# One product pair for q and k per chunk, behind the next chunk's transposes; x loaded in four parts; half of the first norms on VectorE

## What was changed

x comes in four transfers, and the moments start with each of them. W1 W2 and W3 stand side by side in one weight array, so that one pair of products per chunk gives q on partitions 0 to 63 and k on 64 to 127; two duplicate weight loads go. Since the doubled rows are no longer in PSUM, the high part of k is written by two operations and the low part too. The normed tiles of chunks 1 and 3 are written by VectorE in two operations each, those of chunks 0 and 2 by ScalarE. In the first step the products of chunk c-1 stand behind the transposes of chunk c, each chunk in a bank of its own; the second step's chunks have a bank each too.

```diff
-            sp.dma_start(r3[:, :, 0:D], x_d...).then_inc(s_x, 16)
+            for c in range(NCH):
+                sp.dma_start(r3[:, 4 * c:4 * c + 4, 0:D], x_d[c * CH:(c + 1) * CH, :]...).then_inc(s_x[c], 16)
             loads = [(ident[:, :], ident_d), (w1t[:, :], w1t_d),
-                     (w22[:, 0:DA], w2_d), (w22[:, DA:2 * DA], w2_d),
-                     (w33[:, :, 0:DA], ...), (w33[:, :, DA:2 * DA], ...),
+                     (w2[:, :], w2_d),
+                     (wqk[:, :, DA:2 * DA], w3_d.rearrange("(k p) n -> p k n", p=P)),
...
             def qk_high(s, n, psum):
-                for b, dst in ((0, qs), (1, kh)):
-                    act.wait_ge(s_qp[b], NCH * s + n + 1)
-                    act.activation(dst[:, cols], psum[b], ACT.Copy, scale=SQK).then_inc(s_qh[b], 1)
+                act.wait_ge(s_qp, NCH * s + n + 1)
+                act.activation(qs[0:DA, cols], psum[0:DA, :], ACT.Copy, scale=SQK).then_inc(s_qh[0], 1)
+                act.activation(kh[0:DA, cols], psum[DA:P, :], ACT.Copy, scale=SQK)
+                act.activation(kh[DA:P, cols], psum[DA:P, :], ACT.Copy, scale=SQK).then_inc(s_qh[1], 1)
...
-            act.wait_ge(s_x, 16)
+            for c in range(NCH):
+                act.wait_ge(s_x[c], 16)
             act.wait_ge(s_w12p, 1)
-            act.activation(w12[:, :, :], pS[:, 0:KD * P], ACT.Copy).then_inc(s_w12, 1)
+            act.activation(wqk[:, :, 0:DA], pS[:, 0:KD * DA]..., ACT.Copy).then_inc(s_w12, 1)
             act.wait_ge(s_nrm, 1)
-            normed(0, xc, r3, s_xc)
-            for n in range(NCH):
-                qk_high(0, n, banks[n % 2])
+            relus(xc, r3, s_xc[0], 0)
+            xt_copies(0, 0)
+            relus(xc, r3, s_xc[0], 2)
+            xt_copies(0, 1)
+            qk_high(0, 0, qk_banks[0][0])
+            xt_copies(0, 2)
+            qk_high(0, 1, qk_banks[0][1])
+            xt_copies(0, 3)
+            qk_high(0, 2, qk_banks[0][2])
+            qk_high(0, 3, qk_banks[0][3])
...
-            dve.wait_ge(s_x, 16)
-            moments(r3, 0, NT)
+            moments(r3, 0, NT, s_x)     # waits for a part ahead of every fourth tile
             invert_std(0, 0, NT)
             dve.nop().then_inc(s_nrm, 1)
+            for c in (1, 3):
+                for t in range(4 * c, 4 * c + 4):
+                    ins = dve.tensor_scalar(xc[:, t, 0:D], r3[:, t, 0:D], mv[:, t, 0:1], 0.0, ALU.subtract, ALU.max)
+                link(ins)
+                for t in range(4 * c, 4 * c + 4):
+                    dve.tensor_scalar(xc[:, t, 0:D], xc[:, t, 0:D], rstd[:, t:t + 1], None, ALU.mult).then_inc(s_xc[1], 1)
             def qk_low(s, n, psum):
-                dve.scalar_tensor_tensor(qs[DA:P, cols], psum[0][DA:P, :], SQK, qs[DA:P, cols], ...)
+                dve.scalar_tensor_tensor(qs[DA:P, cols], psum[0:DA, :], SQK, qs[0:DA, cols], ...)
                 dve.wait_ge(s_qh[1], NCH * s + n + 1)
-                dve.scalar_tensor_tensor(kl[:, cols], psum[1], SQK, kh[:, cols], ...).then_inc(s_qe[1], 1)
+                for h in range(2):
+                    ins = dve.scalar_tensor_tensor(kl[h * DA:(h + 1) * DA, cols], psum[DA:P, :], SQK, kh[DA:P, cols], ...)
+                ins.then_inc(s_qe[1], 1)
...
             def qk(s, n, psum):
-                for b, wt in ((0, w12), (1, w33)):
-                    for k in range(KD):
-                        ins = mm(psum[b], wt[:, k, :], xt[:, k, n * CH:(n + 1) * CH], k, KD)
-                    ins.then_inc(s_qp[b], 1)
+                for k in range(KD):
+                    ins = mm(psum, wqk[:, k, :], xt[:, k, n * CH:(n + 1) * CH], k, KD)
+                ins.then_inc(s_qp, 1)
...
-            for c in range(NCH):
-                x_transposes(0, c, xc, s_xc)
             pe.wait_ge(s_w12, 1)
-            for n in range(NCH):
-                for k in range(KD):
-                    pe.wait_ge(s_te[k], n + 1)
-                if n >= 2:
-                    for b in range(2):
-                        pe.wait_ge(s_qe[b], n - 1)
-                qk(0, n, banks[n % 2])
+            for c in range(NCH + 1):
+                if c < NCH:
+                    x_transposes(0, c, xc, s_xc[c % 2], 4 * (c // 2) + 4)
+                if c > 0:
+                    for k in range(KD):
+                        pe.wait_ge(s_te[k], c)
+                    qk(0, c - 1, qk_banks[0][c - 1])
```

More of the change, by code:

```diff
@@ L78, in gnn_block_program @@
         w1t = sb("w1t", [DA, D])
-        w22 = sb("w22", [DA, 2 * DA])
-        w33 = sb("w33", [P, KD, 2 * DA])
-        w12 = sb("w12", [P, KD, 2 * DA])
+        w2 = sb("w2", [DA, DA])
+        wqk = sb("wqk", [P, KD, 2 * DA])
         u12 = sb("u12", [P, 8 * D])
@@ L182, in gnn_block_program @@
         banks = [pT, [pS, pA]]
-        qk_banks = [[pL[:, 0:CH], pL[:, CH:2 * CH]], [pL[:, 2 * CH:3 * CH], pL[:, 3 * CH:4 * CH]]]
+        qk_banks = [[buf[:, n * CH:(n + 1) * CH] for n in range(NCH)] for buf in (pM, pL)]
         g_banks = [pS, pA]
@@ L189, in gnn_block_program @@
         s_l1w = sem("l1_weights_loaded")
-        s_x = sem("x_loaded")
+        s_x = [sem(f"x_loaded{c}") for c in range(NCH)]
         s_xb2 = sem("beta_added_to_x")
@@ L213, in gnn_block_program @@
         s_nrm = sem("norm_ready")
-        s_xc = sem("x_normed")
+        s_xc = [sem("x_normed_by_scalar"), sem("x_normed_by_vector")]
         s_w12p = sem("w12_product")
@@ L218, in gnn_block_program @@
         s_te = [sem("transpose_copied0"), sem("transpose_copied1")]
-        s_qp = [sem("qk_product0"), sem("qk_product1")]
+        s_qp = sem("qk_product")
         s_qe = [sem("qk_split0"), sem("qk_split1")]
@@ L276, in gnn_block_program @@
         xgate = r3
-        WTS = 16 * 14
+        WTS = 16 * 12
         WL1 = 16 * 8
@@ L314, in _ @@
         def _(sp):
-            sp.dma_start(r3[:, :, 0:D], x_d.rearrange("(t p) n -> p t n", p=P)).then_inc(s_x, 16)
+            for c in range(NCH):
+                sp.dma_start(r3[:, 4 * c:4 * c + 4, 0:D], x_d[c * CH:(c + 1) * CH, :].rearrange("(t p) n -> p t n", p=P)).then_inc(s_x[c], 16)
             loads = [(ident[:, :], ident_d), (w1t[:, :], w1t_d),
-                     (w22[:, 0:DA], w2_d), (w22[:, DA:2 * DA], w2_d),
-                     (w33[:, :, 0:DA], w3_d.rearrange("(k p) n -> p k n", p=P)),
-                     (w33[:, :, DA:2 * DA], w3_d.rearrange("(k p) n -> p k n", p=P)),
+                     (w2[:, :], w2_d),
+                     (wqk[:, :, DA:2 * DA], w3_d.rearrange("(k p) n -> p k n", p=P)),
                      (gamma[:, :], gamma_d.partition_broadcast(P)), (beta[:, :], beta_d.partition_broadcast(P))]
@@ L608, in relus @@
                                    scale=rstd[:, t:t + 1]).then_inc(ready, 1)
[L610 to L616, removed]
             act.wait_ge(s_ms, 2 + GEO + EVALS)
             act.activation(xst[:, 0:1], half[:, 0:1], ACT.Exp)
-            act.wait_ge(s_x, 16)
+            for c in range(NCH):
+                act.wait_ge(s_x[c], 16)
             act.wait_ge(s_w12p, 1)
-            act.activation(w12[:, :, :], pS[:, 0:KD * P], ACT.Copy).then_inc(s_w12, 1)
+            act.activation(wqk[:, :, 0:DA], pS[:, 0:KD * DA].rearrange("p (k n) -> p k n", k=KD), ACT.Copy).then_inc(s_w12, 1)
             act.wait_ge(s_nrm, 1)
-            normed(0, xc, r3, s_xc)
-            for n in range(NCH):
-                qk_high(0, n, banks[n % 2])
+            relus(xc, r3, s_xc[0], 0)
[8 more added lines that the diff above has]
+            qk_high(0, 3, qk_banks[0][3])
             for b in range(G4):
@@ L635, in _ @@
                 if u == NT - G4:
-                    qk_high(1, 2, qk_banks[0])
+                    qk_high(1, 2, qk_banks[1][2])
                 if j < NT:
@@ L673, in _ @@
                 if u == NT // 2:
-                    qk_high(1, 0, qk_banks[0])
-                    qk_high(1, 1, qk_banks[1])
+                    qk_high(1, 0, qk_banks[1][0])
+                    qk_high(1, 1, qk_banks[1][1])
             x_scaled(NT - 1)
             x_columns(NT - 1)
-            qk_high(1, 3, qk_banks[1])
+            qk_high(1, 3, qk_banks[1][3])
             xu_copy(NT - 1)
@@ L802, in loop, with moments @@
                     fresh()
-            def moments(src, t0, t1):
+            def moments(src, t0, t1, loaded=None):
                 for t in range(t0, t1):
+                    if loaded and t % 4 == 0:
+                        dve.wait_ge(loaded[t // 4], 16)
                     ins = dve.bn_stats(stats[:, t, :], src[:, t, 0:D])
@@ L836, in qk_low @@
                 dve.wait_ge(s_qh[0], NCH * s + n + 1)
-                dve.scalar_tensor_tensor(qs[DA:P, cols], psum[0][DA:P, :], SQK, qs[DA:P, cols],
+                dve.scalar_tensor_tensor(qs[DA:P, cols], psum[0:DA, :], SQK, qs[0:DA, cols],
                                          ALU.mult, ALU.subtract).then_inc(s_qe[0], 1)
                 dve.wait_ge(s_qh[1], NCH * s + n + 1)
-                dve.scalar_tensor_tensor(kl[:, cols], psum[1], SQK, kh[:, cols],
```

(34 more changed lines are left out.)

## The computation

```python
h = jnp.maximum(_layernorm(x, axis=-1), 0.0)
x = x + _L0_gnn_ref(h, adj, W1, W2, W3, U1, U2, U3, gamma, beta)

def _adj_from_feats(Xa, W1, W2, W3):        # called in each of two steps
    Q = Xa @ W1                             # W1, W3: 256 x 64, W2: 64 x 64
    K = Xa @ W3
    logits = Q @ W2 @ K.T
    ...                                     # keep, per row, the largest weights that sum to 0.9
    return softmax(masked, axis=1)

for s in range(2):
    A = _adj_from_feats(Xa, W1, W2, W3)
    Xf = Rf @ Xf; Xb = Rb @ Xb; Xa = A @ Xa     # Rf, Rb: adjacency, normalised by rows and columns
    Z = Z + (Xf @ U1[s] + Xb @ U2[s] + Xa @ U3[s])
```

## Where the time went without the edit

| what | before |
|---|---|
| median of three runs | 1531.62 us |
| the profiled execution, its own time | 1527.91 us |
| span of its profile | 1525.7 us |
| busy: PE, VectorE, ScalarE, GpSimd | 1155.1, 1222.3, 561.5, 243.5 us |
| chain that ended last, by engine | VectorE 55%, PE 33%, issue 6%, ScalarE 4% |
| x in one transfer of 2048 KB, issue to landing | 8.3 us |
| VectorE's first statistics on the chain, 16 tiles | 5.33 us from 9.08 us |
| PE's wait for all weights, until | 17.3 us |
| granted TensorE clock, 20 to 52 us | 1.00 |

### Its profile

How to read it: one execution, slowest core, us unless ns; L and a number is a source line. 1 busy time by engine, 2 the same in 40 slices (tenths; PEclk the granted TensorE clock), 3 DMA queues, 4 the chain that set the end, 5 groups by cost and what they waited for, 6 DMA issues and landing times.

```text
span 1525.7 us, 13659 instructions
## 1 busy us (share of the span) xinstructions
PE 1155.1 (76%) x4532; PEld 810.4 (53%) x4532; DVE 1222.3 (80%) x1946; ACT 561.5 (37%) x1244; POOL 243.5 (16%) x149
## 2 busy tenths in 40 slices
PE   3788789689874989990688568931980559999998
PEld 2456566568653644440445244511550547888887
DVE  2699878979795089997899989998999881777784
ACT  3455353355221257940556456630110132211110
POOL 0000011120110100211021002000110540543430
PEclk9989899899996999995799879975995789999999
DMA  5023110211100010210011101100020000122211
GB/s 166 1 97 111 70 63 17 73 70 39 63 8 5 14 56 12 92 69 35 0 37 67 35 1 50 55 35 0 28 83 0 26 1 0 60 93 93 90 68 38
DMA packets 22598, 73.22 MB, mean 48 GB/s; under 512 B 2896, under 2 KB 11024, under 8 KB 16368
## 3 DMA queue, kind: packets, MB, share of 16 engines
q1 hardware_dynamic: 16192, 60.86, 11.3%
q10 hardware_dynamic: 4608, 6.29, 1.1%
q0 software_dynamic: 1712, 5.12, 1.0%
HBM read 63.87 MB, written 8.39 MB: 47 GB/s over the span
## 4 chain that ended last, share of the span: by engine, by line
DVE 55%; PE 33%; issue 6%; ACT 4%; DVEq 1%; POOL 1%; DMA 1%; ACTq 0%; POOLq 0%
PE pM L1367 27%; DVE junk L868 16%; DVE low L910 5%; DVE top L912 5%; DVE low L966 4%; DVE nmax L846 3%; PE pL L1367 3%; DVE low L950 2%; PE pM L1477 2%; DVE em L975 1%; DVE em L939 1%; ACT ew L506 1%; DVE low L964 1%; DVE stats L807 1%; DVE junk L968 1%
## 5 line engine op out<-in xcount | busy, mean ns | idle before, releaser
L1477 PE MATMUL pM<-ident,em 128*128 128x128 f32 x448 | 68.2, 303 | 240.7 <-DVE dinv L1161 239.8
L1367 PE MATMUL pM<-g,adjb 128*128 128x512 f32 x512 | 222.9, 592 | 0.5 <-ACT g L596 0.5
L564 ACT ACTIVATE emt<-pM 128x512 f32<-128x512 f32 x128 | 70.7, 596 | 384.6 <-PE pM L1477 384.6
L868 DVE SCALAR_TENSOR_TENSOR junk<-ew,cur 128x2048 uint8<-128x2048 f32 x88 | 203.4, 2366 | 3.4 <-issue 2.6
L1477 PEld LDWEIGHTS pM<-ident,em 128*128 128x128 f32 x448 | 59.3, 157 | 256.4 <-DVE dinv L1161 247.5
L1367 PEld LDWEIGHTS pM<-g,adjb 128*128 128x128 f32 x512 | 97.1, 190 | 117.7 <-issue 115.8
L1367 PE MATMUL pM<-r,emt 128*128 128x256 f32 x512 | 128.2, 406 | 9.7 <-ACT emt L564 9.7
L1367 PE MATMUL pM<-xc,emt 128*128 128x256 f32 x512 | 124.1, 397 | 2.2 <-ACT emt L564 1.1
L1367 PE MATMUL pM<-xc,adjb 128*128 128x257 f32 x512 | 119.6, 387 | 7.7 <-ACT ew L506 5.3
L1367 PEld LDWEIGHTS pM<-r,emt 128*128 128x128 f32 x512 | 103.0, 205 | 32.6 <-issue 9.8
L1367 PE MATMUL pM<-r,adjb 128*128 128x258 f32 x512 | 114.2, 380 | 1.2 <-issue 1.0
(11 more groups left out here) (299 smaller groups left out, 2012.2 us busy)
## 6 DMA issues: line engine op xcount, KB each, us to landing
adjb<-in_adjt SPq DMA_DIRECT2D x48, 1024.0 KB, 4.8
pu_spill<-pub ACTq DMA_DIRECT2D x16, 256.0 KB, 2.2
pub<-pu_spill SPq DMA_DIRECT2D x16, 256.0 KB, 5.1
r<-in_x SPq DMA_DIRECT2D x1, 2048.0 KB, 8.3
z_spill<-aux POOLq DMA_DIRECT2D x16, 128.0 KB, 2.2
xc<-z_spill POOLq DMA_DIRECT2D x1, 2048.0 KB, 9.4
g<-in_x SPq DMA_DIRECT2D x1, 2048.0 KB, 11.1
out_x<-ew ACTq DMA_DIRECT2D x16, 128.0 KB, 1.7
```

The lines of the kernel that those rows point to most:

```text
L564: act.activation(emt[:, 4 * c:4 * c + 4, :], pT[1 - c % 2][:, :], ACT.Copy).then_inc(s_et, 1)
L868: passes.append(mark(dve.scalar_tensor_tensor(like_ew(junk[:, t % 2, :], t), ew_of(t), cur[:, col(t), 0:1], ew_of(t), ALU.is_ge, ALU.mult, ...
L1367: return pe.matmul(out, lhs, rhs, start=(k == 0), stop=(k == n - 1))
L1477: ins = pe.transpose(pT[1 - c % 2][:, m * P:(m + 1) * P], columns(em_of(T), T, i), ident[:, :])
```

## Timing with the edit

Change in run time: -0.54%.

The changed kernel takes 1520.90 us in the median of six runs (1518.05 to 1524.40); the kernel before, run beside it, 1529.05 us (1526.43 to 1532.72). The ratio is 0.9946, with a 95% interval of 0.993 to 0.9962: 8.15 us less by the medians. First the head of its page.

What follows compares the result with a forecast made beforehand. PE was taken to bound the serial start, the first 48 us: low parts near 39 us instead of 48 gain 9 us, 1.4 us is given back, net about 7.6 us less. Predicted 1524 us, range 1517 to 1530.

Steps and rivals of the forecast that it cites:

- The norms start only 1 to 1.5 us earlier: Start of the first step: weight loads stay almost as they are, so ScalarE's norms start 1 to 1.5 us earlier, near 18.7 us.
- some 4 us were forecast: Start of the norms: the four loads of x should bring the moments forward by some 4 us, most of it lost waiting.
- From there 20.5 us to the end of the low parts: First step, norms to low parts: ScalarE tiles 2.0 us, PE about 15.3, tail about 3.2; low parts end near 39 us.
- PE running nearly without a gap: First step, after ScalarE's four tiles: transposes and products run on PE nearly without a gap, about 15.3 us.
- ScalarE's copies fitting between: First step, beside PE's transposes and products: ScalarE's copies fit between and VectorE's chunks are ready in time.
- The mis-sized term: First step on PE: four chunks of transposes at 1.97 us each, within the about 15.3 us of PE work.
- The products: First step on PE: four pairs of q and k products take half of the 14.75 us of before.
- the tail of three high and two low operations: End of the first step's split: three high parts at 0.61 us and two low parts at 0.70 us, about 3.2 us.
- All of the 9 us comes through to the search: First step: low parts end near 39 us instead of 48, 9 us gained, all on the chain.
- 1.4 us given back at the second step's low parts: Second step, amid the search: low parts of two chunks each gain one operation of 0.69 us, together 1.4 us.
- The last chunk that the step makes was to come out even: End of the first step: the last chunk saves half of its products and pays about as much in longer splits.
- Nothing later absorbs the gain: Rest of the kernel after the first stage and second step: nothing later should absorb the net of about 7.6 us.

## Review

### Why the prediction was right

Forecast were 1524 us, 7.6 us less, with 1517 to 1530 as the range; 1520.90 us were measured, 8.15 us less. The sum held, in part because two errors in it cancel.

- **The norms start only 1 to 1.5 us earlier, as ScalarE first copies the product of the weights: right.** The first normed tile came at 18.94 instead of 20.05 us, while the norms were ready 3.1 us earlier (some 4 us were forecast). With x in one load again it came at 20.26 us: the split load is worth 1.3 us.
- **From there 20.5 us to the end of the low parts, with PE running nearly without a gap and ScalarE's copies fitting between: 18.9 us; one term was mis-sized.** PE did run nearly without a gap, from 21.05 to 34.52 us with one wait of 0.72 us. That wait is for a copy that stood behind high parts in ScalarE's queue, which works without a pause from 23.5 to 34.1 us: the copies just failed to fit. With all norms put back on ScalarE, and no more work for PE, the length grew by 1.9 us. The mis-sized term is the transposes. Four chunks at 1.97 us were forecast, 7.9 us; 5.4 us were measured, 3.65 us for the first two chunks and 0.87 us for each of the others. The 1.97 us was read from a stretch of the kernel before in which PE ran at half pace, although the clock column reads 1.00 there: the pace doubled at 33.9 us in that kernel and at 25.0 us in the changed one. What made it double earlier was not tested. The products took 7.4 us, and the tail of three high and two low operations 3.26 us, both as forecast.
- **All of the 9 us comes through to the search: near.** 10.3 us at the low parts became 9.3 us at the first row maximum. The longer split leaves PE without work for 3.4 us ahead of the logits, the granted clock falls from 1.00 to 0.84 and 0.74 in the next two stretches of 4 us, and the first logits take 2.88 instead of 1.90 us. This step was not in the forecast. With one low operation per chunk left out PE waited 2.7 us, the clock stayed at 1.00 and the logits took 1.90 us. The Trainium skill (TensorE: Matmul & The Clock Gate, section The HAM clock gate) says that "the default state is throttled, and activity releases the throttle"; the trace agrees, with 0.74 of full speed behind that wait.
- **1.4 us given back at the second step's low parts: right,** 1.5 us. The last chunk that the step makes was to come out even: from its first product to its last low part it takes 5.3 us instead of 5.1.
- **Nothing later absorbs the gain: open.** In the profiled executions 2 us more were lost near 475 us. With two pairs of products put back in both steps the same wait appeared, so the added low parts are not its cause; what it waits for stays open. Near 1200 us the profiled execution lost more, where GpSimd's addition took 4.02 instead of 0.63 us. The medians of six runs keep 8.15 us.

That the forecast of 7.6 us came so near to 8.15 us is partly luck: the transposes were forecast 2.5 us too long, and against that stand PE's wait of 0.7 us, 1.0 us of slower logits and the later losses, none of them in the sum. And 2.6 of the 3.1 us between 1524 and 1520.90 us come from the kernel before, whose median of six runs is 1529.05 us where that of the first three was 1531.62 us.

The main cause of the gain is that the first stage, from the start to the first row maximum, became 9.3 us shorter (40.84 against 50.13 us), with half of the products of q and k and their longer split running beside the next chunk's work. The single pair does not do it alone. Put into the kernel before by itself, it gave nothing (ratio 1.0003, 0.9992 to 1.0013): 3.3 us at the low parts, and those went into slower logits and the second step. All other parts without the pair gave 0.997 (0.9949 to 0.9991). Together they gave 0.9946 (0.993 to 0.9962); the last two intervals overlap. Beside the other parts the pair is worth 4.7 us at the low parts, since the longer split behind each product then runs while PE works on the next chunk; with all transposes ahead of the products, VectorE's 2.1 us per chunk held the chain instead. VectorE's half of the norms is worth 1.9 us at the low parts, the order of products and transposes 1.3 us, the split load 1.3 us at the first normed tile. These are traces of single executions; for the three small parts no time with an interval was taken, so what each is worth in the whole time is not shown.

### What to carry to other kernels

Halving the products of a stage pays only as far as the copies behind them are hidden: count the operations that the smaller product adds per chunk on the engines that split it, and look for the queue that then runs without a pause. A duration read from a row of PE holds only for the clock that stood there: the transposes cost 1.97 us a chunk in one kernel and 0.87 us in the other. Where the clock column reads full, compare the start-to-start times of equal products on both sides of the row. A part that gives nothing by itself may still carry half of a joint gain, so test a part both ways, alone and taken out.

### What the runs showed of the hardware

- Transposes of 128 x 128 fp32 ran at 0.21 us each ahead of the first clock record of a trace and at 0.11 us behind it, products of fp32 at 0.86 and 0.43 us a record. The clock column reads 1.00 on both sides. The records begin at 33.9 us in the kernel before, at 25.0 us in the changed one. So the column reads full where PE ran at half pace.
- Transposes alone can bring the full pace: with all transposes ahead of the first product of q and k it came at 24.7 us, amid the transposes, and the 16 that followed took 1.97 us. In the kernel before, with waits of 1.0 us between its bunches of transposes, it came only at 33.9 us, amid the first products.
- A wait ahead of short products can cost more than its own length. Eight logits products took 1.90 us behind a wait of 2.7 us, at a granted clock of 1.00; 2.88, 3.27 and 3.56 us behind waits of 3.4 us in three kernels; and 3.54 us behind 4.7 us with the pair alone in the kernel before, at 0.60 from 44 to 48 us.
- GpSimd's addition of 128 x 256 took 4.02 us while VectorE's scan of 2048 columns ran and ended 0.4 us behind it, against 0.63 us without. The Trainium skill (SBUF — State Buffer, section SBUF: two separate sides) calls the port pair that the two engines share "an exclusive lock, not a bandwidth split"; the trace agrees, with an end at 1205.47 us behind the scan's 1205.04 us.
